# Preparing the next layer's projection weights inside half steps instead of between two layers

## The edit

`run` gives the two preparations to the steps themselves. The four chunks for keys and queries of the next layer are rounded in the last step of a layer, on ScalarE after the exponentials and ahead of the copies of the values, and subtracted on VectorE after the probabilities and ahead of the sums of squares. The two for values are rounded where they were, at the end of the third step, and subtracted in the fourth step after the keys have been turned, not before. For this the last quad of a layer is taken out of the inner loop, and the first layer's quads are all written out.

```diff
@@ -669,34 +669,31 @@
     TWO = 2 * P
 
 
-    def run(engine, step, round_kq=None, round_v=None):
-
-        def both(pair, par=None):
+    def run(engine, step):
+
+        def both(pair, par=None, **last):
             step(Tile(pair, 0, par))
-            step(Tile(pair, 1, par))
-
-        def quad(pair):
+            step(Tile(pair, 1, par), **last)
+
+        def quad(pair, **last):
             both(pair, 0)
-            both(pair + 1, 1)
+            both(pair + 1, 1, **last)
 
         def first_pairs(l):
-            if round_kq is not None:
-                round_kq(l)
             both(l * POS, 0)
-            step(Tile(l * POS + 1, 0, 1))
-            if round_v is not None:
-                round_v(l)
-            step(Tile(l * POS + 1, 1, 1))
-
-        step(Tile(-1, 1))
+            step(Tile(l * POS + 1, 0, 1), round_v=l)
+            step(Tile(l * POS + 1, 1, 1), split_v=l)
+
+        step(Tile(-1, 1), new_kq=0)
         first_pairs(0)
-        quad(2)
-        with engine.Fori(2, POS // 2) as n:
+        for n in range(1, POS // 2 - 1):
             quad(n * 2)
+        quad(POS - 2, new_kq=1)
         with engine.Fori(1, DEPTH - 1) as l:
             first_pairs(l)
-            with engine.Fori(1, POS // 2) as n:
+            with engine.Fori(1, POS // 2 - 1) as n:
                 quad(l * POS + n * 2)
+            quad(l * POS + POS - 2, new_kq=l + 1)
         first_pairs(DEPTH - 1)
         with engine.Fori(1, POS // 2 - 1) as n:
             quad(n * 2 + (DEPTH - 1) * POS)
@@ -1165,7 +1162,26 @@
                 return nc.scalar.activation(ge[0:m, c, :], bank(b)[0:m, columns], ACT.Gelu,
                                             bias=col(b1_all[0:m, 1, c, :], f.layer))
 
-            def step(a):
+            def round_chunk(l, chunk):
+                nc.scalar.activation(w_hi[:, chunk * BANK:(chunk + 1) * BANK], weights(chunk),
+                                     ACT.Copy).then_inc(w_rounded, 1)
+
+            def round_keys_queries(l):
+                act.wait_ge(wkq_in, (l + 1) * 32)
+                wait(act, k_done, l * (2 * ROWS))
+                for chunk in range(2):
+                    round_chunk(l, chunk)
+                wait(act, q_done, l * (2 * ROWS))
+                for chunk in range(2, 4):
+                    round_chunk(l, chunk)
+
+            def round_values(l):
+                act.wait_ge(wv_in, (l + 1) * 16)
+                wait(act, v_done, l * (2 * ROWS))
+                for chunk in range(4, W_CHUNKS):
+                    round_chunk(l, chunk)
+
+            def step(a, new_kq=None, round_v=None, split_v=None):
                 t, o = a.lag(3), a.lag(4)
                 f, g = a.back(3), a.back(3)
                 if t.live:
@@ -1203,6 +1219,8 @@
                 if a.seq == 0 and f.live:
                     wait(act, gelu_warmed, f.pair)
                     nc.scalar.activation(warm[:, 1:2], warm[:, 1:2], ACT.Gelu, scale=0.0).then_inc(gelu_warmed, 1)
+                if new_kq is not None:
+                    round_keys_queries(new_kq)
                 if t.live:
                     wait(act, v_halo[t.seq], t.pair * 16)
                     for half in range(2):
...
+                if round_v is not None:
+                    round_values(round_v)
...
@@ -1366,7 +1367,23 @@
                                                           ALU.add, ALU.add)
                 last.then_inc(x_ready, 1)
 
-            def step(a):
+            def rest_of_weights(l, chunks, done):
+
+                wait(dve, done, l * (2 * ROWS))
+                for chunk in chunks:
+                    s = slice(chunk * BANK, (chunk + 1) * BANK)
+                    dve.wait_ge(w_rounded, l * W_CHUNKS + chunk + 1)
+                    nc.vector.tensor_tensor(w_lo[:, s], weights(chunk), w_hi[:, s].bitcast(F32),
+                                            ALU.subtract).then_inc(w_split, 1)
+
+            def rest_of_kq(l):
+                rest_of_weights(l, range(2), k_done)
+                rest_of_weights(l, range(2, 4), q_done)
+
+            def rest_of_v(l):
+                rest_of_weights(l, range(4, W_CHUNKS), v_done)
+
+            def step(a, new_kq=None, round_v=None, split_v=None):
                 t, w, f, g = a.lag(3), a.back(2), a.back(3), a.back(3)
                 first_half, second_half = a.seq == 0, a.seq == 1
                 if a.live:
@@ -1376,6 +1393,8 @@
                     wait(dve, k_sum, a.index)
                     turn_keys(a, 0, 0, kq[a.par][a.seq][:, 0])
                     turn_keys(a, 0, 1, kq_sin[:, 0]).then_inc(k_turned, 1)
+                if split_v is not None:
+                    rest_of_v(split_v)
                 if a.live:
                     dve.wait_ge(q_done, a.index * 2 + 2)
                     wait(dve, tq_done, (a.index - 3) * 2)
@@ -1417,6 +1436,8 @@
                     wait(dve, pt_done, t.index * 2)
                     nc.vector.tensor_tensor(pn[:, 8:BLOCKS, :], exponents(1), over_keys(1, er),
                                             ALU.mult).then_inc(p_ready[1], 1)
+                if new_kq is not None:
+                    rest_of_kq(new_kq)
                 if a.live:
                     dve.wait_ge(k_halved, a.index + 1)
                     dve.wait_ge(q_halved, a.index + 1)
...
```

More of the change, by code:

```diff
@@ L1229, in step @@
                     last.then_inc(gelu_done, 1)
[L1231 to L1250, removed]
+                if round_v is not None:
+                    round_values(round_v)
+            run(nc.scalar, step)
         @block.vector
@@ L1429, in step @@
                     add_attention(w)
[L1431 to L1447, removed]
+            run(nc.vector, step)
 def phase_three(nc, stack, new_sem, new_sb, bank, env):
```

## The computation

```python
def attn_layer(x, Wqkv, qs, ksc, Wo):
    b, n, _ = x.shape
    qkv = x @ Wqkv                                   # 128 -> 3 * 1024
    q, k, v = jnp.split(qkv, 3, -1)
    q, k, v = (sh(q), sh(k), sh(v))                  # 16 heads of 64
    q = l2norm(q) * qs
    k = l2norm(k) * ksc
    q = q * cos * scale + rotate_half(q) * sin * scale
    k = k * cos * inv + rotate_half(k) * sin * inv
    out = local_attention(q, k, v)                   # windows of 32, the last one and this one
    out = out.transpose(0, 2, 1, 3).reshape(b, n, INNER)
    return out @ Wo

def ffn_layer(x, g, bln, W1, b1, W2, b2):
    xn = (x - mu) / jnp.sqrt(var + 1e-05) * g + bln
    a, gate = jnp.split(xn @ W1 + b1, 2, -1)
    return a * jax.nn.gelu(gate, approximate=False) @ W2 + b2

for i in range(6):
    x = attn_layer(shift_tokens(x), Wqkv[i], q_scale[i], k_scale[i], Wo[i]) + x
    x = ffn_layer(shift_tokens(x), ln_g[i], ln_b[i], W1[i], b1[i], W2[i], b2[i]) + x
```

## Baseline

| | |
|---|---|
| time, median of 3 runs | 2003.21 us (2003.06 to 2005.4) |
| the profiled execution's own time | 2002.12 us |
| its span | 2000.3 us |
| TensorE busy | 1715.0 us (86%) |
| VectorE busy | 1536.5 us (77%) |
| GpSimd busy | 1457.2 us (73%) |
| ScalarE busy | 1349.0 us (67%) |
| mean granted TensorE clock, share of full speed | 0.966 |

### Profiler output for the unedited kernel

How to read it: one execution, slowest core, us unless ns; L and a number is a source line. 1 busy time by engine, 2 the same in 40 slices (tenths; PEclk the granted TensorE clock), 3 DMA queues, 4 the chain that set the end, 5 groups by cost and what they waited for, 6 DMA issues and landing times. The chain is left out here.

```text
span 2000.3 us, 51383 instructions
## 1 busy us (share of the span) xinstructions
PE 1715.0 (86%) x18608; PEld 1330.4 (67%) x18608; DVE 1536.5 (77%) x2890; ACT 1349.0 (67%) x2486; POOL 1457.2 (73%) x1497
## 2 busy tenths in 40 slices
PE   6844899988999988999888999988999988999984
PEld 2322677767777767777767777767777777777773
DVE  5985878877878868878778878777778788788754
ACT  4012777677777777687777787777776776777862
POOL 2947887777787777787867778867877877877730
PEclk8976999999999999999999999999999999999997
DMA  4000211011211011211111211101210110210110
GB/s 128 0 0 11 64 36 38 24 38 33 81 38 34 24 39 36 77 38 34 35 28 36 77 38 34 37 26 36 87 36 26 37 35 25 59 35 24 35 31 29
DMA packets 48083, 78.92 MB, mean 39 GB/s; under 512 B 13428, under 2 KB 32258, under 8 KB 47810
## 3 DMA queue, kind: packets, MB, share of 16 engines
q1 hardware_dynamic: 47938, 76.94, 13.4%
HBM read 25.80 MB, written 1.05 MB: 13 GB/s over the span
## 5 line engine op out<-in xcount | busy, mean ns | idle before, releaser
L856 POOL TENSOR_TENSOR kq<-kq,inv 128x512 f32<-128x512 f32 x384 | 393.9, 1047 | 36.7 <-DVE inv L1296 36.6
L1270 DVE TENSOR_TENSOR kq<-PS,turn_tab 128x1024 f32<-128x1024 f32 x192 | 235.1, 1224 | 202.9 <-PE PS L938 187.0
L843 POOL TENSOR_TENSOR kq<-kq,kq_sin 128x512 f32<-128x512 f32 x192 | 244.9, 1275 | 129.7 <-DVE kq_sin L1270 129.7
L936 PE MATMUL PS<-w_hi,x_hi 128*128 128x512 f32 x576 | 270.3, 469 | 53.1 <-DVE w_lo L1437 28.0
L849 POOL TENSOR_TENSOR sqr<-sqr 128x512 f32<-128x512 f32 x192 | 245.1, 1278 | 83.9 <-ACT sqr L1124 80.7
L941 PE MATMUL PS<-ident,kq 128*128 128x128 f32 x1536 | 231.6, 279 | 70.1 <-ACT pT L1158 61.9
L941 PEld LDWEIGHTS PS<-ident,kq 128*128 128x128 f32 x1536 | 179.8, 143 | 147.3 <-issue 80.5
L1124 ACT ACTIVATE sqr<-PS 128x512 f32<-128x512 f32 x384 | 207.5, 592 | 59.0 <-DVE kq_sin L1270 56.7
L844 POOL TENSOR_TENSOR kq<-kq,kq_sin 128x512 f32<-128x512 f32 x192 | 244.7, 1274 | 0.0
L1135 ACT ACTIVATE kT<-PS 128x512 f32<-128x512 f32 x192 | 115.5, 602 | 189.7 <-PE PS L941 189.6
L1270 DVE TENSOR_TENSOR kq_sin<-PS,turn_tab 128x1024 f32<-128x1024 f32 x192 | 233.3, 1215 | 0.0
(11 more groups left out here) (140 smaller groups left out, 3574.4 us busy)
## 6 DMA issues: line engine op xcount, KB each, us to landing
vs<-vn SPq DMA_DIRECT2D x96, 384.0 KB, 3.8
vs<-vn SPq DMA_DIRECT2D x94, 128.0 KB, 3.1
wkq<-in_Wqkv SPq DMA_DIRECT2D x12, 512.0 KB, 6.1
rope_in<-in_rope SPq DMA_DIRECT2D x48, 128.0 KB, 3.7
w_v<-in_Wqkv SPq DMA_DIRECT2D x6, 512.0 KB, 8.0
w_o<-in_Wo SPq DMA_DIRECT2D x6, 512.0 KB, 5.1
w<-in_W SPq DMA_DIRECT2D x6, 341.0 KB, 5.0
X<-in_x SPq DMA_DIRECT2D x2, 512.0 KB, 5.2
```

Source lines behind the costliest of these rows:

```text
L843: nc.gpsimd.tensor_tensor(whole[:, :, 0:HALF], whole[:, :, 0:HALF], sines[:, :, HALF:DH], ALU.add)
L856: nc.gpsimd.tensor_tensor(part, part, by.unsqueeze(2).to_broadcast([P, 8, DH]), ALU.mult).then_inc(hat, 1)
L936: nc.tensor.matmul(bank(b), hi, w_hi[:, columns], start=True, stop=False)
L1270: return nc.vector.tensor_tensor(dst, src, wide(turn_tab[a.par][:, n, c, :]), ALU.mult)
```

## Forecast, written ahead of the run

Four engines pass tiles on, so time per pair of tiles counts. Gains of 2.9 us a turn, 14.5 us for five, plus about 1.5 us for written-out passes, make 16 us: 1987 us, between 1978 and 1997.

## Measured

The edit hardly moved the run time (+0.27%).

The kernel became slower: 2008.07 us (median of 11 runs, 2007.03 to 2011.31) against 2003.06 us (11 runs, 2002.3 to 2005.4), a ratio of 1.0027 with a 95% interval of 1.0018 to 1.0036. The forecast was 1987 us.

What follows compares the result with a forecast made beforehand.

Steps and rivals of the forecast that it cites:

- 2.7 us of subtracting: VectorE, end of a layer's last step: almost no slack, so some 2.7 us of the four subtractions stay on the path.
- 2.0 us off the turn's cost: Pair preparing the keys' and queries' weights: its extra cost falls from 4.7 to 2.7 us, 2.0 us a turn.
- the 10 us gain: Keys' and queries' share of the forecast gain over five turns, at 2.0 us a turn.
- the price of all five turns: Keys' and queries' pair plus values' pair: a turn costs about 4.7 + 1.8 = 6.5 us, five 32.5 us, the most available.
- The values' part: Values' weights: keys are turned while VectorE waits for ScalarE's rounding; cost falls from 1.8 to 0.9 us a turn.
- ScalarE's early roundings: Four roundings (2.19 us) behind the exponentials, mostly during VectorE's sums and reciprocals; head outputs up to 2.2 us later, in parallel.
- The prediction's own case for a slower kernel: Roundings and subtractions add up (4.9 us), values win nothing, five code gaps of about 3.5 us: some 2021 us; slower 0.07.
- The written-out loop passes: Five loop passes written out in the code: about 1.5 us gained in all.

## Looking back

### Why the prediction was wrong

**The main cause.** The change moved VectorE's four subtractions of a turn from a stretch in which GpSimd had little to do to one in which it works without a pause. Side by side the two engines hold each other up: the four took 5.89 us, and GpSimd's additions 1.72 us in place of 1.27. With GpSimd held back until the subtractions were done, and nothing else altered, they took 3.21 us and the kernel took 1989.94 us, a ratio of 0.9927 to the kernel before; the change alone had 1.0027.

**The step that failed.** The forecast put 2.7 us of subtracting on the path at each turn and took 2.0 us off the turn's cost. The forecast does not say where the 2.7 us come from; they are four times the duration of one subtraction where nothing disturbed it, 0.69 us. The term measured 5.89. A duration was carried to a new place without looking at who works there. The profile before had the warning: the same instruction, of one shape, ran from 678 to 1526 ns, and the four at the last turn took 3.35 us, not 2.7, because the second of them met GpSimd's normalising and took 1.53 us; the normalising itself took 2.49 us where it mostly takes 2.04. In the step to which the four were sent, GpSimd normalises, adds and multiplies its table back to back. Here the move cost 1.8 to 3.2 us a turn, 11.5 us for five, in place of the 10 us gain.

How the two engines hold each other up can be read from the single instructions at that turn, after the change:

```profile
1610.56 1.04 POOL L853 TENSOR_TENSOR kq<-kq,inv 128x512 f32<-128x512 f32 x1
1610.76 1.39 DVE L1376 TENSOR_TENSOR w_lo<-wkq,w_hi 128x512 fp32r<-128x512 f32 x1
1611.57 1.72 POOL L840 TENSOR_TENSOR kq<-kq,kq_sin 128x512 f32<-128x512 f32 x1
1612.08 1.76 DVE L1376 TENSOR_TENSOR w_lo<-wkq,w_hi 128x512 fp32r<-128x512 f32 x1
1613.25 1.72 POOL L841 TENSOR_TENSOR kq<-kq,kq_sin 128x512 f32<-128x512 f32 x1
1613.76 1.75 DVE L1376 TENSOR_TENSOR w_lo<-wkq,w_hi 128x512 fp32r<-128x512 f32 x1
1614.92 1.18 POOL L919 TENSOR_TENSOR turn_tab<-rope_in,scales 128x256 f32<-128x256 f32 x1
1615.43 1.22 DVE L1376 TENSOR_TENSOR w_lo<-wkq,w_hi 128x512 fp32r<-128x512 f32 x1
```

They take turns. Each subtraction ends some 0.55 us behind the end of a GpSimd instruction (1612.15 behind 1611.60, 1613.84 behind 1613.29, and so on), and each addition some 1.13 us behind the end of a subtraction. One subtraction with one addition thus takes some 1.7 us, where alone they take 0.68 and 1.27, 1.95 one after the other: running them at the same time saved little, and VectorE had to sit out GpSimd's additions. Not every VectorE instruction suffers: the multiplies that turn the heads, with one input in PSUM, took 1.21 to 1.23 us at every place in the changed kernel, beside GpSimd or not.

The Trainium skill, in "SBUF — State Buffer", section "Who interferes with whom", says that a VectorE instruction with two inputs in SBUF contends with a GpSimd instruction that reads SBUF, and its section "Summary: rules for kernel authors" says that the second of the two to issue is blocked until the first finishes. The traces agree: both engines' instructions grew, and the ends above lie as they would if each waited for the other's to be done. An addition grew by 0.45 us, less than a whole subtraction, as it started only 0.6 us ahead of the end of one.

The forecast also read the price of all five turns from the last one. There the pair with the keys' and queries' weights took 40.75 us, at the others 41.4, 43.1, 42.9 and 43.0, and the values' pairs 38.0 in place of 37.8. Five turns cost some 41 us by this measure, not 32.5, so more was to be had than the forecast allowed. At the three turns at which the loop over the layers goes round, VectorE stood idle for 2.5 to 2.6 us ahead of its subtractions, with nothing that the profile shows to wait for; at the last turn it did not. After the change a gap of 2.5 us is still there at these three, ahead of the turn of the keys.

**A second loss behind the first.** The late turn of the keys left TensorE almost without work, 0.66 us in 4, and then its granted clock fell. Busy time by stretch of the changed kernel (start and end, length, busy us and instructions of each engine, granted clock, DMA share, GB/s):

```profile
1620.00:1624.00 4.00, 0.66 (x5) 0.20 (x2) 3.69 (x8) 0.00 (x0) 2.04 (x2) 1.00 0.02 4
1624.00:1628.00 4.00, 2.01 (x29) 1.58 (x31) 2.93 (x5) 3.61 (x7) 3.66 (x3) 0.59 0.00 0
1628.00:1632.00 4.00, 4.00 (x47) 3.14 (x44) 2.39 (x6) 0.74 (x2) 2.21 (x4) 0.56 0.00 0
```

The same stretches of the kernel in which GpSimd waits:

```profile
1602.00:1606.00 4.00, 3.75 (x26) 3.06 (x24) 3.58 (x11) 1.66 (x3) 2.63 (x3) 1.00 0.01 4
1606.00:1610.00 4.00, 1.37 (x33) 1.11 (x33) 3.57 (x5) 2.96 (x6) 3.01 (x3) 1.00 0.00 0
1610.00:1614.00 4.00, 4.00 (x75) 3.14 (x71) 3.63 (x9) 1.39 (x3) 3.25 (x5) 1.00 0.00 0
```

Most of the time between 1624 and 1632 us TensorE ran at the lower of its two levels, 1.2 in place of 2.4 GHz. The kernel before already had such a fall at this turn, behind 4 us in which TensorE was busy for 0.62, but it lasted about half as long:

```profile
1612.00:1616.00 4.00, 0.62 (x3) 0.57 (x4) 3.87 (x7) 0.48 (x1) 2.49 (x2) 1.00 0.00 0
1616.00:1620.00 4.00, 4.00 (x16) 3.28 (x15) 2.84 (x3) 1.61 (x3) 0.24 (x1) 0.57 0.00 0
1620.00:1624.00 4.00, 4.00 (x62) 3.19 (x62) 2.65 (x4) 3.18 (x7) 3.52 (x3) 1.00 0.02 4
```

TensorE's two score groups and the projection behind them show the price of the lower level, in the timeline of the changed kernel and then of the one in which GpSimd waits:

```profile
1625.99 0.61 PE L957 MATMUL PS<-masks,ident 128*128 128x512 bf16 x1 [3.62 <-ACT kT L1132]
...
1628.43 0.61 PE L957 MATMUL PS<-masks,ident 128*128 128x512 bf16 x1
...
1630.88 0.79 PE L933 MATMUL PS<-w_hi,x_hi 128*128 128x512 f32 x1
```

```profile
1608.63 0.39 PE L959 MATMUL PS<-masks,ident 128*128 128x512 bf16 x1 [2.88 <-ACT kT L1134]
...
1610.04 0.39 PE L959 MATMUL PS<-masks,ident 128*128 128x512 bf16 x1
...
1611.44 0.50 PE L935 MATMUL PS<-w_hi,x_hi 128*128 128x512 f32 x1
```

From the first mask to the projection it is 4.89 us in one and 2.81 in the other: 2.1 us. With the 2.7 us by which the subtractions differ (5.89 against 3.21) that is 4.8 of the 5.1 us between the two kernels at this turn. The clock is not always kept: in the 30 us around the five turns its mean was 0.94, 0.89, 0.94, 0.94 and 0.94 before the change, 0.89 each time in the changed kernel, and 0.94, 0.94, 1.00, 0.89 and 1.00 with GpSimd waiting.

**What held.** The values' part was forecast at 0.9 us a turn and gave 0.79 to 0.95, even though its two subtractions now also run beside GpSimd and grew from 1.29 to 3.05 us; VectorE had idle time there to take it. ScalarE's early roundings even helped: with VectorE's subtractions alone put back at the end of the step the kernel took 1993.46 us, a ratio of 0.9945 to the kernel before, and 5.4 us less than with both engines' work for keys and queries back between the layers. With GpSimd held back and the subtractions undisturbed, the turns gain 7.8 us in all by the intervals (1.8, 1.1, 2.2, 0.1 and 2.7), where 10 were forecast, and the kernel comes to within 3 us of the forecast's 1987. That nearness is partly luck: a turn gained anything from 0.1 to 2.7 us, least where the clock's mean was 0.89, and not 2.0 each time. The prediction's own case for a slower kernel was another: roundings and subtractions that add up, and a gap for code at each written-out quad, some 2021 us. That is not what made it slower, since with the quads and the roundings left where the change put them and GpSimd held back it was faster than before.

**The written-out loop passes.** The forecast gave them 1.5 us. The pair next to a pass that is written out did become 0.1 to 0.4 us shorter, but one pair in the last layer, whose loop the change left as it was, became longer: 40.3 us in the changed kernel against 36.1 before, and 38.5 to 40.0 in the three variants of it that were run. In the changed kernel TensorE stood there for 1.94 us between the two halves of its first projection with nothing that the profile shows to wait for:

```profile
1770.45 0.39 PE L933 MATMUL PS<-w_hi,x_hi 128*128 128x512 f32 x1 [1.94 <-issue]
```

The queue that brings instructions moved 2.23 MB in place of 1.59. That this gap is a wait for code was not tried. All intervals outside the turns and the values' pairs together, with the longer pair among them, lost 0.9 us in the changed kernel, and between 0.7 lost and 0.9 won in its variants; so the 1.5 us were not there, and in the changed kernel 0.9 us of the loss came from these intervals. With keys and queries prepared between the layers again, and the loops as in the changed kernel, the kernel took 1998.89 us, 5.8 us less than the kernel before.

### What to carry to other kernels

The duration of an instruction belongs to its place: before moving work between engines' idle times, read the least and greatest duration of that instruction, find out what ran beside the long ones, and look whether the same runs at the new place. Here it paid to keep VectorE operations with both inputs in SBUF and GpSimd's additions apart in time, even by a wait that made GpSimd 2.43 us later at the turn: the kernel became 1.0% faster by it. A price that is read at one turn should be read at the others too. Idle time that a move creates on TensorE can be paid twice, once as idle time and again at the lower clock.

### What the runs showed of the hardware that was not expected

One subtraction of 128x512 took 0.68 us with GpSimd quiet and 1.4 us at the median, up to 1.78, with GpSimd adding. Both sides lose: four subtractions took 5.89 us, 3.2 more than four times 0.68, while the three GpSimd instructions beside them took 0.45 us more each. The two engines took turns, instruction by instruction, so that a subtraction and an addition at the same time took 1.7 us against 1.95 one after the other. And work that came late on VectorE cost TensorE its clock: 1.00 granted up to then, 0.59 and 0.56 in the 8 us behind it, where the kernel before had 0.57 for 4 us.
